# Attention b in fp32r: the second half of a weighing moved behind the next query projection, with one result bank and three projection banks from the second pass on

**Trace summary.** How to read it: one execution, slowest core, us unless ns; L and a number is a source line. 1 busy time by engine, 2 the same in 40 slices (tenths; PEclk the granted TensorE clock), 3 DMA queues, 4 the chain that set the end, 5 groups by cost and what they waited for, 6 DMA issues and landing times. The chain is left out here.

```text
span 2914.9 us, 45065 instructions
## 1 busy us (share of the span) xinstructions
PE 2763.5 (95%) x15401; PEld 2338.3 (80%) x15401; DVE 1867.8 (64%) x3781; ACT 1391.4 (48%) x3418; POOL 794.2 (27%) x725
## 2 busy tenths in 40 slices
PE   6899999999999998999889999999999999999999
PEld 5687778777777877888678888888888888887887
DVE  6677767777777675444666766666666676665443
ACT  5676666666665564333344444444444444443332
POOL 2455666666666651100112101010101020000000
PEclk8999999999999999999989999999999999999999
DMA  5333222322232303100003101011201020002000
GB/s 183 107 114 130 99 90 84 112 88 80 96 101 93 104 25 134 37 1 1 1 1 80 37 22 37 23 37 22 37 11 49 1 59 1 1 12 109 15 15 29
DMA packets 94017, 166.00 MB, mean 57 GB/s; under 512 B 10160, under 2 KB 50656, under 8 KB 93792
## 3 DMA queue, kind: packets, MB, share of 16 engines
q1 hardware_dynamic: 93792, 163.12, 18.0%
HBM read 141.85 MB, written 21.23 MB: 56 GB/s over the span
## 5 line engine op out<-in xcount | busy, mean ns | idle before, releaser
L1501 POOL TENSOR_TENSOR ab_w_lo<-ab_w_raw,ab_w_hi 128x1024 fp32r<-128x1024 f32 x16 | 40.3, 2518 | 932.9 <-ACT ab_w_hi L1496 932.9
L1764 ACT ACTIVATE ab_prob<-psum,ab_ng 128x512 f32<-128x512 f32 x256 | 176.3, 689 | 220.0 <-DVE ab_ng L1853 216.6
L1770 ACT ACTIVATE ab_pt_hi<-psum 128x512 fp32r<-128x512 f32 x256 | 139.3, 596 | 186.3 <-PE psum L1649 186.1
L305 DVE TENSOR_TENSOR ffn_hid<-ffn_gate,psum 128x512 f32<-128x512 f32 x88 | 60.5, 687 | 218.0 <-PE psum L84 213.6
L648 POOL TENSOR_SCALAR aa_prob<-aa_prob,aa_ri 128x128 f32<-128x128 f32 (+3 forms) x256 | 136.8, 546 | 223.8 <-DVE aa_ri L1230 223.8
L84 PE MATMUL psum<-g_xt_hi,aa_xs 128*128 128x512 f32 x512 | 194.2, 424 | 1.0 <-DVE g_xt_lo L1145 1.0
L1867 DVE TENSOR_TENSOR ab_pt_lo<-psum,ab_pt_hi 128x512 fp32r<-128x512 f32 x256 | 164.4, 683 | 44.1 <-ACT ab_pt_hi L1770 43.9
L1850 DVE TENSOR_REDUCE ab_mx<-psum 128x1 f32<-128x512 f32 x256 | 175.5, 686 | 0.6 <-DVE ab_ng L1853 0.6
L1016 ACT ACTIVATE aa_prob<-psum,aa_mx 128x128 f32<-128x128 f32 (+3 forms) x256 | 132.4, 523 | 74.8 <-DVE aa_mx L1224 74.4
L84 PE MATMUL psum<-ab_xt_hi,ab_w_hi 128*128 128x512 f32 x384 | 154.2, 402 | 4.5 <-DVE ab_xt_lo L149 4.5
L84 PE MATMUL psum<-ab_pt_hi,ab_v_hi 128*128 128x256 f32 x512 | 149.2, 291 | 7.5 <-DVE ab_pt_lo L1867 7.2
(11 more groups left out here) (296 smaller groups left out, 9335.1 us busy)
## 6 DMA issues: line engine op xcount, KB each, us to landing
aa_xs<-xt_dram SPq DMA_DIRECT2D x112, 512.0 KB, 4.1
aa_z_raw<-in_w SPq DMA_DIRECT2D x66, 256.0 KB, 4.3
w_dram<-g_w SPq DMA_DIRECT2D x33, 256.0 KB, 4.7
xt_dram<-aa_xs SPq DMA_DIRECT2D x16, 512.0 KB, 3.9
wt_a<-w_dram SPq DMA_DIRECT2D x6, 768.0 KB, 12.5
wt_b<-w_dram SPq DMA_DIRECT2D x6, 768.0 KB, 11.7
aa_stage<-in_Wo SPq DMA_DIRECT2D x16, 256.0 KB, 2.7
ab_w_raw<-in_wq_codes SPq DMA_DIRECT2D x8, 512.0 KB, 3.6
```

What stands on the lines that cost most here:

```text
L305: ve.tensor_tensor(hid[:, i % 2, :], gate[:, i % 2, :], x_bank(i, 1), ALU.mult).then_inc(s_hid.sem)
L1764: ac.activation(prob[:, t % 2, :], b_sc[t % 2][:, :], ACT.Exp, bias=ng[:, t:t + 1], scale=SCALE, accum_out=rs[:, t:t + 1]).then_inc(s_exp.sem)
L1770: ac.activation(pt[0][:, :, t * P:(t + 1) * P], b_t[t % 2][:, :].rearrange("p (j t) -> p j t", j=TPB), ACT.Copy).then_inc(s_thi.sem)
```

**Timings so far.**

| What | Before |
|---|---|
| time, median of 3 (lowest to highest) | 2916.77 us (2914.21 to 2918.69) |
| the profiled execution: time / span | 2916.7 us / 2914.9 us |
| TensorE (PE) busy, share of the span | 2763.5 us, 95% |
| VectorE (DVE) busy | 1867.8 us, 64% |
| ScalarE (ACT) busy | 1391.4 us, 48% |
| 1800 to 1900 us, inside attention b: PE / DVE / ACT busy | 98.98 / 66.87 / 44.35 us, granted clock 1.00 |
| 1900 to 2000 us: PE / DVE / ACT busy | 99.22 / 67.31 / 42.16 us, granted clock 1.00 |

**Task.**

```python
x = x + _L0_attn_b_ref(_layernorm(x, axis=-1), ...)

def _L0_attn_b_ref(x, wq_codes, wq_scales, bq, ...):
    q = _mxfp4_matmul(x, wq_codes, wq_scales) + bq      # w = codes * repeat(scales, 32)
    k = _mxfp4_matmul(x, wk_codes, wk_scales) + bk
    v = _mxfp4_matmul(x, wv_codes, wv_scales) + bv
    ...
    scores = jnp.einsum('bqhd,bkhd->bhqk', q, k) / jnp.sqrt(jnp.float32(HEAD_DIM))
    attn = jax.nn.softmax(scores, axis=-1)
    out = jnp.einsum('bhqk,bkhd->bqhd', attn, v).reshape(B, S, NUM_HEADS * HEAD_DIM)
    return _mxfp4_matmul(out, wo_codes, wo_scales) + bo
```

**Patch.** The second half of a step's weighing is issued after the next step's beginning, behind the projection of the query of the step after that, for all steps from the second pass on but the last of each pass ("deferred"). From then on all results go to the first result bank, and the second joins the two projection banks. Where a deferred weighing meets an output projection, the latter moves behind the score tiles 2 and 3, and VectorE's additions for it are interleaved with the normalising.

```diff
-        b_pj, b_sc, b_t, b_o = g.banks[0:2], g.banks[2:4], g.banks[4:6], g.banks[6:8]
+        b_pj, b_sc, b_t, b_o = g.banks[0:2] + g.banks[7:8], g.banks[2:4], g.banks[4:6], g.banks[6:8]
...
-        turn = {u: i for i, u in enumerate(uses)}
+        first = ("q", STEPS + 2)
+        where, free_at, last = {}, {}, {}
+        for i, u in enumerate(uses):
+            n = i % 2 if i < uses.index(first) else (i - uses.index(first) + 2) % 3
+            where[u], free_at[u], last[n] = n, last.get(n, 0), i + 1
+
+        def deferred(s):
+            return s >= STEPS and s % STEPS != STEPS - 1
...
         def bank(use):
-            return b_pj[turn[use] % 2]
+            return b_pj[where[use]]
+
+        def result(s):
+            return b_o[s % 2 if s <= STEPS else 0]
...
# TensorE; the waits of values and project_out change like this one
-                    pe.wait_ge(s_pj.sem, max(turn[use] - 1, 0))
+                    pe.wait_ge(s_pj.sem, free_at[use])
+                    if use == first:
+                        pe.wait_ge(s_olo.sem, s_olo.at(STEPS - 1))
...
-                        pe.wait_ge(s_olo.sem, s_olo.at(s - 2))
+                        pe.wait_ge(s_olo.sem, s_olo.at(s - 2 if s < STEPS else s - 1))
...
-                    ins = matmuls(pe, b_o[s % 2][:, toks], terms)
+                    ins = matmuls(pe, result(s)[:, toks], terms)
...
                     if s + 1 < ALL:
                         project("q", s + 1)
-                    if h == 0 and b > 0:
+                    if deferred(s - 1):
+                        weigh_values(s - 1, 1)
+                    if h == 0 and b > 0 and not deferred(s - 1):
                         project_out(p, b - 1)
                     turn_probs(s, 0)
                     turn_probs(s, 1)
                     scores(s, (2, 3))
+                    if h == 0 and b > 0 and deferred(s - 1):
+                        project_out(p, b - 1)
...
-                    weigh_values(s, 1)
+                    if not deferred(s):
+                        weigh_values(s, 1)
...
# ScalarE
                     if s + 1 < ALL:
                         project("q", s + 1)
+                    if deferred(s - 1):
+                        weigh_values(s - 1)
...
-                    weigh_values(s)
+                    if not deferred(s):
+                        weigh_values(s)
...
# VectorE; weigh_values moves as on ScalarE
+                    late = h == 0 and b > 0 and deferred(s - 1)
...
-                    if h == 0 and b > 0:
-                        project_out(p, b - 1)
+                    if deferred(s - 1):
+                        weigh_values(s - 1)
+                    if h == 0 and b > 0 and not late:
+                        project_out(p, b - 1, range(TPB))
...
-                    normalise(s, (2, 3))
+                    for t in (2, 3):
+                        if late:
+                            project_out(p, b - 1, (t - 2,))
+                        normalise(s, (t,))
+                    if late:
+                        project_out(p, b - 1, (2, 3))
```

More of the change, by code:

```diff
@@ L1627, in values @@
                         use = ("v", p, b, i)
-                        pe.wait_ge(s_pj.sem, turn[use] - 1)
+                        pe.wait_ge(s_pj.sem, free_at[use])
                         pe.wait_ge(s_wlo_vo.sem, s_wlo_vo.at(p, 2))
@@ L1776, in weigh_values @@
                     ac.wait_ge(s_pj_mm.sem, s_pj_mm.at("o", *divmod(s // PAIR - 1, B), TPB - 1))
-                    ac.activation(o2[0][:, h, :], b_o[s % 2][:, :], ACT.Identity,
+                    ac.activation(o2[0][:, h, :], result(s)[:, :], ACT.Identity,
                                   bias=bcol[:, 2, p * PAIR + h:p * PAIR + h + 1]).then_inc(s_ohi.sem)
@@ L1872, in weigh_values, with project_out @@
                     ve.wait_ge(s_ohi.sem, s_ohi.at(s))
-                    ve.scalar_tensor_tensor(out=o2[1][:, h, :], in0=b_o[s % 2][:, :],
+                    ve.scalar_tensor_tensor(out=o2[1][:, h, :], in0=result(s)[:, :],
                                             scalar=bcol[:, 2, p * PAIR + h:p * PAIR + h + 1], in1=f32(o2[0][:, h, :]),
                                             op0=ALU.add, op1=ALU.subtract).then_inc(s_olo.sem)
-                def project_out(p, b):
-                    for t in range(TPB):
+                def project_out(p, b, tiles):
+                    for t in tiles:
                         use, x = ("o", p, b, t), x_tile(g, b * TPB + t)
@@ L1967, in _ @@
                             values(p + 1, 0)
-                        project_out(p, B - 1)
+                        project_out(p, B - 1, range(TPB))
                 low_out(2)
```

**After the run.** New time over old: 0.9932, so faster.

The changed kernel takes 2899.92 us (median of 5, 2896.41 to 2903.24) against 2918.69 us for the kernel before, run beside it (median of 5, 2914.21 to 2928.09): 18.8 us less. The ratio is 0.9932, with a 95% interval from 0.9912 to 0.9953. The profiled execution after has a span of 2899.7 us, 15.2 us under that of before.

What follows compares the result with a forecast made beforehand. TensorE, busy 99% in attention b, was taken to set the end, so only gaps between matmuls count: 10 us from deferred weighings plus 8 us from a third projection bank, 18 us off, giving 2899 us, range 2892 to 2909.

Steps and rivals of the forecast that it cites:

- the deferral: At the weighing's second half, waiting for the transposed probabilities' low half: 28 gaps of 0.35 us in passes 1 to 7, 10 us.
- the third bank: At the output projection's second tile, waiting for the query's bank to be evicted: 28 projections of 0.3 us, 8 us.
- TensorE sets the pace, so only what stands between matmuls can be gained: In attention b TensorE is busy 99% at full clock, VectorE two thirds full; work is only reordered.
- the gap between output tiles needs a third bank: The output projection's second tile starts 0.38 us too late, until the query's bank is evicted; another bank gives room.
- The single result bank costs nothing: Before the next step's first half, two evictions of about 0.7 us fit into some 5 us of TensorE work.
- The delay of the probabilities: Result's eviction ahead of them makes tiles 2 and 3 late by 0.5 us in 49 deferred steps: 24 us, 2923 us.
- the 0.3 us by which the maxima were to be delayed: On VectorE, evictions between the query's and the transposes' delay them about 0.3 us, against over a microsecond of slack.

**Why the prediction was right.**

The forecast was 2899 us; the measured median is 2899.92 us, 18.8 us under before. That the two agree within 1 us is luck: five runs of the kernel spread over 6.8 us, and of the sum's two terms the deferral came to 8.8 us instead of 10 and the third bank to 10.9 us instead of 8.

**The main cause.** From the third to the seventh pass of attention b TensorE rests only in gaps of under half a microsecond in its own stream, and the change closes two kinds of them. The matmuls are the same, and the granted clock is 1.00 before and after. A pass of attention b went from 152.61 to 149.80 us, and seven of the eight passes are changed, 19.7 us. The one kind is the projection's wait for a PSUM bank: with the third projection bank alone the pass took 151.06 us (-1.55) and the kernel 0.9971 of before. The other is the weighing's wait for the low part of the transposed probabilities: with the deferral added to that bank the pass fell by another 1.26 us, net of a new wait of 0.44 us.

**"TensorE sets the pace, so only what stands between matmuls can be gained": right.** Busy shares would not have shown the gaps' size. A modelled matmul of 0.39 us covers 0.16 us of every gap, since normal starts are 0.23 us apart; before, the starts said 0.34 us where the wait entry said 0.18. Reading starts was what made the sum.

**The deferral, 28 gaps of 0.35 us, 10 us: right, with two errors that nearly cancel.** The gap costs more than 0.35 us: the matmul behind a wait is also slower to be followed (0.22 us instead of 0.12 at 256 columns), so 0.45 us each; the four of a pass are 1.7 us (one of them is shorter, 0.37 us). But the deferral also brings a new wait, 0.49 us a pass, which stands six times in the kernel: 2.9 us. Net 1.26 us a pass, 8.8 us in seven. The size per gap had been worked out from 33 waits with 7.2 us in all; one of them is the single wait of 1.4 us at the end of the block (2649.60 us), and without it the same working gives 0.34 us.

**The third bank, 28 gaps of 0.3 us, 8 us: right in mechanism, low in size.** With the bank alone the pass lost 1.55 us, 10.9 us in seven passes. In most passes three gaps are 0.38 us and the one at the end 0.22 us, and each is followed by 0.31 us instead of 0.23 to the next start: 3 x 0.46 + 0.30 = 1.68 us. In two of the five passes measured one of the three is smaller (at most 0.19 us between two starts); summed start by start over the five, these gaps and the late starts behind them cost 1.58 us a pass. The term took 4 x 0.3.

**That the gap between output tiles needs a third bank: half right.** The change also moves the output projection away from the query projection, and the prediction gave that no price. Moved alone, with two banks, and judged by one trace, it takes 0.76 us off the pass; the second tile's wait goes and a shorter one appears at the third tile, whose bank waits for an addition that VectorE makes behind its maxima (0.34 us between starts instead of 0.23; with the deferral and two banks the tile started at 1790.46 us and the addition had ended at 1790.36 us). Beside move and deferral the bank is worth 0.86 us a pass.

**The single result bank costs nothing: right.** Its two evictions end 3.4 us before the bank is wanted (1807.20 and 1810.59 us), and with the banks changed alone the pass fell by 1.55 us, against 1.58 us that the closed gaps cost before. The delay of the probabilities (named as the strongest way to a slower kernel, 24 us) did not come. Even the 0.3 us by which the maxima were to be delayed did not show: they start 2.78 us behind the transposes of tiles 0 and 1 before and after, and 1.3 us of slack were left before the next transposes, as before.

**What the prediction left out: the query weights of the next pass.** The deferral also moves whatever follows forward, here a query projection whose weights are written by VectorE just in time. With the seventh step of the pass not deferred (its weighing gained nothing, since a first half stood before it) the wait was gone and the pass took 149.31 us. The miss cost 0.49 us in each of six passes, 2.9 us, within the range.

**One more thing that the sum did not have.** In the last pass of the kernel before, the output projection stands still for 0.88 us, waiting for the result's low part; the measuring of the output tiles on VectorE is in front of it. TensorE's timeline before:

```profile
2619.97 0.50 PE L84 MATMUL psum<-ab_w_hi,ab_o_hi 128*128 128x512 f32 x1 [0.88 <-DVE ab_o_lo L1873]
```

After, behind the score tiles, it starts without a wait. That is part of why attention b as a whole gained 21.1 us where seven passes give 19.7 us. Another 0.78 us lies in its last stretch, from the first weighing half of the last step to the last output matmul (2644.41 to 2660.34 us before, 2628.56 to 2643.71 us after). There TensorE waits 0.63 and 1.41 us in both kernels and then runs at the lower of its two clock levels (1.2 GHz) for a while: the granted clock was 0.52 from 2650 to 2656 us before and 0.66 from 2634 to 2638.5 us after. The lower clock lasted into the output projection before (starts 0.43 us apart) and not after (0.23 us), though after that projection waited 0.44 us for the result's low part. In the kernel with the deferral and the banks of before the granted clock stayed at 1.00 (2638 to 2650 us) behind the same two waits, so the fall isn't the same in every trace. No experiment ties it to the change; all of it was read from the two traces only.

The Trainium skill (Perfetto Trace Analysis, Optimizing Tensor Performance) says that independent matmul groups should rotate through different PSUM banks, so that emptying one overlaps the next group. The runs agree, and they show how many banks it took here: two banks already rotate, but an output tile takes only 1.4 us, and the query's bank was empty at 1819.42 us (end of VectorE's low part) where the second tile was due at 1819.14 and started at 1819.52, so two banks left a gap of 0.38 us and three none. The same page of the Trainium skill (Optimization Strategy) says that a gap that keeps repeating can mean too few buffers. Here that held for one of the two repeating gaps, which went with the bank alone; the other went with the order alone.

**What to carry to other kernels.**

On a saturated TensorE look at the distances between matmul starts, not at idle time: a gap of 0.34 us shows as 0.18 us or not at all, and closing eight such gaps made a pass 1.8% shorter. A group that waits for the engines behind can trade places with an independent one; then look at what comes forward in its place, and leave the order alone where nothing waited (moving the seventh step's weighing too cost 0.49 us a pass and closed no gap). Before giving a bank or a buffer to a wait, try whether a change of order already hides it: here the order alone gave half of what the third bank gave.

**What the runs showed of the hardware.**

A wait costs more than its gap. The start after the waiting matmul comes late too: 0.31 us instead of 0.23 at 512 columns (1790.46 to 1790.77 us with two banks) and 0.22 instead of 0.12 at 256 columns (1820.19 to 1820.41 us with the third bank alone). That adds 0.08 to 0.10 us to each gap that is closed, a fifth to a third of it. The same 0.31 us stands behind every group of transposes (1811.60 to 1811.92 us before), with no wait there, so something other than the wait can cause it too; what it is was not tried.
